# Query and key blocks of 512 rows, output products on 32 tiles, DMA transposes and an unscaled ternary weight in a windowed attention layer

### What is the reference?

```python
xn = layernorm(x)                                   # over the 1,024 columns
q, k, v = xn @ w_q + b_q, xn @ w_k + b_k, xn @ w_v + b_v
# 16 heads of 64; row s sees the keys s-3 .. s+3 that exist (kernel 7)
scores = einsum('bhsd,bhskd->bhsk', q, k_win) / 8
out = einsum('bhsk,bhskd->bhsd', softmax(scores), v_win)
scale = max(mean(abs(weight)), 1e-5)
tern = clip(round(weight / scale), -1, 1)
y = x + out @ w_o + b_o + xn @ (tern * scale).T
```

### Which lines change?

Tiles of x are now 33 of 128 rows that do not overlap, and xnt is one ring of 1,536 columns for each group of 128 features, with the first 128 columns repeated at its end. Windows of 122 queries stay for scores, softmax and values, but they are read as slices of the rings; queries and keys are projected in eight blocks of 512 rows into rings of 1,024 columns (the first 128 repeated), and the last six keys by themselves (k_rest). The attended values go into a ring of 512 columns, from which the output product is made on 32 tiles of 128 rows, as the ternary product is. The transposes of the softmax weights and of all tiles of x but the first five are DMA transposes issued by SyncE. The ternary weight holds -1, 0 and 1: the attended values are divided by scale and the value bias added when they leave PSUM, on VectorE and not on ScalarE as before, and the sum is multiplied by scale in the last addition; bias_row is gone. Projections share three PSUM banks. The weights arrive in another layout, one semaphore per quarter, keys first. The order of work in a window is new, and values are made two windows ahead.

```diff
-ROWS = TQ * (NW - 1) + KW + 3
+NT = 32
+NX = 33
+ROWS = 128 * NX
+PT = 5
+RX = 1536
+RK = 1024
+RA = 512
+PX, PK = RX + 128, RK + 128
 NEG = -1.0e30
...
-        xnt = [sb(f"xnt{k}", 8 * BW * KW, BF16) for k in range(3)]
-        qt = [sb(f"qt{k}", 8 * BW * TQ, BF16) for k in range(2)]
-        kt = [sb(f"kt{k}", 8 * BW * KW, BF16) for k in range(2)]
-        v_sb = [sb(f"v{k}", H, BF16) for k in range(2)]
-        x_sb = [sb(f"x{k}", H, F32) for k in range(NX)]
...
+        xnt = sb("xnt", 8 * PX, BF16)
+        qt = sb("qt", 8 * PK, BF16)
+        kt = sb("kt", 8 * PK, BF16)
...
+        att = sb("att", 8 * RA, BF16)
...
+        p_p, p_s, p_f, p_a = ps("p_p", 1536), ps("p_s", 1024), ps("p_f", 1024), ps("p_a", 512)
...
+        def weight_load(n, d):
+            q.dma("gpsimd", f"{n}{d}", lambda e: e.dma_start(
+                w_b[n][:, 2048 * d:2048 * d + 2048], w_h[n][128 * d:128 * d + 128, :]), (n, d))
...
+        def to_columns(j):
+            q.need("sync", ("xn", j))
+            if j >= 12:
+                i = j - 12
+                q.need("sync", ("f", i), ("v", min((128 * i + 127) // TQ, NW - 1)), ("qk", i // 4))
+            elif j >= 9:
+                q.need("sync", ("tern", 3), ("tern", 4))
+            col = 128 * (j % 12)
+            q.dma("sync", f"t{j % 2}", lambda e: e.dma_start_transpose(
+                xnt3[:, :, col:col + 128], xn[j % 2][:, :]), ("xt", j))
+            if j >= 12 and j % 12 == 0:
+                q.dma("sync", "tm", lambda e: e.dma_start_transpose(
+                    xnt3[:, :, RX:RX + 128], xn[j % 2][:, :]), ("xm", j))
+                q.point[("xt", j)] = q.point[("xm", j)]
+                q.point[("xs", j)] = (f"t{j % 2}", q.count[f"t{j % 2}"])
...
+            if n >= 3:
+                q.need("tensor", ("pev", n - 3))
+            return n, p_p[:, 512 * (n % 3):512 * (n % 3) + 512]
+        def wide(src, n):
+            return w_b[src][:, :].rearrange("p (a k n) -> p a k n", a=1024 // n, k=8, n=n)
...
+        def ring_copy(eng, dst3, c, b, f, key):
+
+            at = 512 * b % RK
+            if at == 0 and b:
+                q.do(eng, lambda e: f(e, dst3[:, c, RK:RK + 128], slice(0, 128)))
+            q.do(eng, lambda e: f(e, dst3[:, c, at:at + 512], slice(0, 512)), key)
...
         def q_job(b, c):
             n, bank = next_bank()
-            nw = nwin(b)
-            q.need("tensor", ("w", "wq"), *[("xnt", BW * b + w) for w in range(nw)])
+            q.need("tensor", ("wq", c // 2))
+            for j in range(4 * b, 4 * b + 5):
+                tile_ready("tensor", j)
+            lo = 512 * b % RX + 3
             for k in range(8):
                 q.do("tensor", lambda e, k=k: e.matmul(
-                    bank[:, 0:TQ * nw],
-                    w_b["wq"][:, k * H + 128 * c:k * H + 128 * c + 128],
-                    block_cols(b, k)[:, 0:nw, 3:3 + TQ],
-                    start=(k == 0), stop=(k == 7)), ("pj", n) if k == 7 else None)
+                    bank, wide("wq", 256)[:, c // 2, k, 128 * (c % 2):128 * (c % 2) + 128],
+                    xnt3[:, k, lo:lo + 512], start=(k == 0), stop=(k == 7)),
+                    ("pj", n) if k == 7 else None)
             q.need("scalar", ("pj", n), "bq8")
-            if b >= 2:
-                q.need("scalar", ("s", BW * (b - 2) + BW - 1, 1))
-            q.do("scalar", lambda e: e.activation(
-                qt[b % 2][:, c * BW * TQ:c * BW * TQ + TQ * nw], bank[:, 0:TQ * nw], AF.Identity,
-                bias=bq8[:, c:c + 1], scale=0.125), ("pev", n))
+            ring_free("scalar", b)
...
+        def k_rest():
+
+            n, bank = next_bank()
+            tile_ready("tensor", 32)
+            for c in range(8):
+                for k in range(8):
+                    q.do("tensor", lambda e, c=c, k=k: e.matmul(
+                        bank[:, 8 * c:8 * c + 6], wide("wk", 256)[:, c // 2, k, 128 * (c % 2):128 * (c % 2) + 128],
+                        xnt3[:, k, 4096 % RX:4096 % RX + 6], start=(k == 0), stop=(k == 7)),
+                        ("pj", n) if c == 7 and k == 7 else None)
+            q.need("vector", ("pj", n))
+            q.do("vector", lambda e: e.tensor_tensor(
+                kt3[:, :, RK:RK + 6], bank[:, 0:64].rearrange("p (c n) -> p c n", c=8, n=8)[:, :, 0:6],
+                bias[:, 8:16][:, :, None].broadcast_to([128, 8, 6]), ALU.add), ("pev", n))
+            q.point["k_rest"] = q.point[("pev", n)]
...
+        def to_keys(i, hf):
+            q.need("sync", ("en", i, hf))
+            q.need("sync", ("av", i - 1, hf) if i >= 1 else ("tern", 7))
+            q.dma("sync", f"e{hf}", lambda e: e.dma_start_transpose(et[hf], en[hf][:, :]), ("et", i, hf))
...
         def att_evict(i, hf):
+            q.need("vector", ("av", i, hf), "bvs")
+            lo, n = TQ * i % RA, min(TQ, OWN - TQ * i)
+            free = (TQ * i + n - 1) // 128 - RA // 128
+            if free >= 0:
+                q.need("vector", ("o", free))
+            else:
+                q.need("vector", ("tern", 5), ("tern", 6))
+            src = p_a[:, 0:4 * TQ].rearrange("p (c n) -> p c n", c=4, n=TQ)
+            cuts = [(0, min(n, RA - lo))] + ([(RA - lo, n)] if lo + n > RA else [])
+            for a, z in cuts:
+                at = (lo + a) % RA
+                q.do("vector", lambda e, a=a, z=z, at=at: e.scalar_tensor_tensor(
+                    att3[:, 4 * hf:4 * hf + 4, at:at + z - a], src[:, :, a:z], wab[:, 10:11],
+                    bvs[:, 4 * hf:4 * hf + 4][:, :, None].broadcast_to([128, 4, z - a]),
+                    ALU.mult, ALU.add), ("att", i, hf))
...
+        def f_proj(t):
...
+            lo = 128 * t % RX + 3
...
+        def o_proj(t):
+            i, lo = last_window(t), 128 * t % RA
+            q.need("tensor", *[("wo", d) for d in range(4)], ("att", i, 0))
...
+        def out_add(t):
+            q.need("vector", ("o", t), ("xrb", t))
+            q.do("vector", lambda e: e.scalar_tensor_tensor(
+                xr[t % NR][:, :], p_f[:, :], wab[:, 9:10], xr[t % NR][:, :], ALU.mult, ALU.add), ("out", t))
...
-        def bias_row():
-            q.need("tensor", ("w", "wo"), "bvb", "wthr")
...
+        need_by = {b: min(n for n in range(NW) if block_of(n) >= b) for b in range(2, 8)}
+        pairs = {}
+        for b in range(2, 8):
+            for c in range(8):
+                pairs.setdefault(need_by[b] - 5 + c // 2, []).append((b, c))
+        done_tile = {last_window(t): t for t in range(NT)}
+        ahead = {last_window(j - 12): j for j in range(12, NX)}
+        waiting = []
         for s in range(NW):
+            n, j, t = s + 1, ahead.get(s), done_tile.get(s)
+            qk = pairs.get(s, [])
+            for w in waiting:
+                out_add(w)
+                store(w)
+                xr_load(w + NR)
+            waiting = []
             if n < NW:
                 scores(n, 0)
                 mask_max(n, 0)
+            if s + 2 < NW:
+                v_job(s + 2, 0)
+                v_job(s + 2, 1)
+            if n < NW:
                 exps(n, 0)
+                scores(n, 1)
+            if not qk:
+                if n < NW:
+                    add_mask(n, 1)
+                att_v(s, 0)
+                att_evict(s, 0)
+                if n < NW:
+                    row_max(n, 1)
+            elif n < NW:
+                mask_max(n, 1)
+            for b, c in qk[:1]:
+                q_job(b, c)
+                k_job(b, c)
+            if qk:
+                att_v(s, 0)
+                att_evict(s, 0)
             if n < NW:
                 weights(n, 0)
+                to_keys(n, 0)
+                exps(n, 1, range(4))
+            for b, c in qk[1:]:
+                q_job(b, c)
+                k_job(b, c)
             if n < NW:
                 exps(n, 1, range(4, 8))
+            if t is not None:
+                f_proj(t)
+            if j is not None:
+                stats(j)
+            if qk:
+                if n < NW:
+                    weights(n, 1)
+                if j is not None:
+                    normalise(j)
+                    to_columns(j)
+                    x_load(j + NS)
+                att_v(s, 1)
+                att_evict(s, 1)
+                if n < NW:
+                    to_keys(n, 1)
+            else:
+                att_v(s, 1)
+                att_evict(s, 1)
+                if n < NW:
+                    weights(n, 1)
+                    to_keys(n, 1)
+                if j is not None:
+                    normalise(j)
+                    to_columns(j)
+                    x_load(j + NS)
+            if s == 28:
+                k_rest()
+            if t is not None:
+                o_proj(t)
+                xr_bias(t + 1)
+                waiting.append(t)
```

More of the change, by code:

```diff
@@ L15 @@
 H = 1024
-NH = 16
 NC = 8
@@ L78, in build_program @@
     q = Queues()
[L79 to L82, removed]
+    NS, NR, NV = 3, 3, 4
```

(187 more changed lines are left out.)

449 lines of the change are left out of this document (149 added, 300 removed).

### What does the profiler show before the change?

The page is one execution under the profiler, slowest core; times in us unless marked ns, Lnnn a source line. Parts: engine busy times, 40 slices in busy tenths (PEclk is TensorE's granted clock), DMA queues, the critical chain, the costliest instruction groups (busy, mean ns, idle before and its releaser), DMA issues.

```text
span 809.1 us, 13208 instructions; the slowest of 8 cores (792.4 to 809.1 us)
## 1 busy us (share of the span) xinstructions
PE 729.5 (90%) x4706; PEld 397.9 (49%) x4706; DVE 488.6 (60%) x616; ACT 386.5 (48%) x1415; POOL 92.2 (11%) x54
## 2 busy tenths in 40 slices
PE   0497686999999999999999999999999999999997
PEld 0253233555545555555555555555555555566654
DVE  2433569667555666666666666666666655566673
ACT  1264214554543445555555555544444454465452
POOL 3002003111100111111111111100121111111100
PEclk9999886888888999999999999999999999999999
DMA  8989604222121122222221222222211111111211
GB/s 190 217 222 215 104 1 156 79 77 91 66 77 43 60 78 78 77 78 78 77 76 64 70 77 77 78 78 78 75 53 53 51 51 52 51 52 52 70 32 40
DMA packets 20913, 66.63 MB, mean 82 GB/s; under 512 B 2672, under 2 KB 2800, under 8 KB 20848
## 3 DMA queue, kind: packets, MB, share of 16 engines
q1 hardware_dynamic: 16496, 57.40, 21.9%
q0 software_dynamic: 4352, 8.39, 6.6%
HBM read 57.39 MB, written 16.78 MB: 92 GB/s over the span
## 4 chain that ended last, share of the span: by engine, by line
PE 45%; ACT 20%; DVE 19%; issue 8%; DMA 6%; SPq 1%; DVEq 0%; POOL 0%; ACTq 0%; POOLq 0%
ACT sm L338 13%; PE p_p L237 11%; PE p_p L255 9%; PE p_p L281 7%; PE p_f L407 7%; PE p_f L396 6%; DVE sm L323 4%; DVE bst L172 3%; DVE nmx L330 3%; DVE xr L429 3%; DMA x<-x 3%; ACT xnt L216 2%; DMA wst<-wft 2%; DVE en L349 2%; PE p_t L358 2%
## 5 line engine op out<-in xcount | busy, mean ns | idle before, releaser
L338 ACT ACTIVATE sm<-sm,nmx 122x128 f32<-122x128 f32 x544 | 211.4, 393 | 33.3 <-DVE nmx L330 28.6
L237 PE MATMUL p_p<-xnt,wq_b 128*128 128x488 bf16 (+1 forms) x576 | 131.9, 375 | 29.7 <-ACT qt L245 28.5
L423 POOL TENSOR_TENSOR xr<-xr,brow 122x1024 f32<-122x1024 f32 (+1 forms) x34 | 80.4, 2367 | 612.1 <-DMA xr<-x 612.1
L264 DVE TENSOR_SCALAR kt<-p_p,bias_sb 128x512 bf16<-128x512 f32 (+1 forms) x72 | 51.9, 720 | 140.1 <-PE p_p L255 140.1
L255 PE MATMUL p_p<-xnt,wk_b 128*128 128x512 bf16 (+1 forms) x576 | 131.3, 373 | 0.0
L281 PE MATMUL p_p<-wv_b,xnt 128*128 128x512 bf16 x544 | 130.1, 395 | 0.0
L396 PE MATMUL p_f<-wft_b,xnt 128*122 128x512 bf16 x544 | 129.8, 394 | 0.2 <-DVE xr L429 0.2
L407 PE MATMUL p_f<-wo_b,att 128*122 128x512 bf16 x544 | 127.6, 389 | 0.0
L338 ACT ACTIVATION_READ_ACCUMULATOR sm<-sm,nmx 122x1 f32 x544 | 104.2, 192 | 0.0
L237 PEld LDWEIGHTS p_p<-xnt,wq_b 128*128 128x128 bf16 x576 | 55.5, 100 | 89.4 <-issue 40.1
L245 ACT ACTIVATE qt<-p_p,bq 128x488 bf16<-128x488 f32 (+1 forms) x72 | 46.0, 638 | 103.3 <-PE p_p L237 103.3
(11 more groups left out here) (55 smaller groups left out, 439.5 us busy)
## 6 DMA issues: line engine op xcount, KB each, us to landing
x<-x SPq DMA_DIRECT2D x34, 512.0 KB, 4.0
xr<-x SPq DMA_DIRECT2D x34, 512.0 KB, 4.5
out<-xr SPq DMA_DIRECT2D x33, 448.0 KB
wq_b<-wq POOLq DMA_DIRECT2D x4, 512.0 KB, 17.3
wk_b<-wk POOLq DMA_DIRECT2D x4, 512.0 KB, 31.7
xr<-wft SPq DMA_DIRECT2D x4, 512.0 KB, 9.7
wv_b<-wv POOLq DMA_DIRECT2D x4, 512.0 KB, 15.0
wo_b<-wo POOLq DMA_DIRECT2D x4, 512.0 KB, 25.2
```

The lines of the kernel that those rows point to most:

```text
L237: q.do("tensor", lambda e, k=k: e.matmul(bank[:, 0:TQ * nw], w_b["wq"][:, k * H + 128 * c:k * H + 128 * c + 128], block_cols(b, k)[:, 0:nw ...
L264: q.do("vector", lambda e: e.tensor_scalar(kt[b % 2][:, c * BW * KW:c * BW * KW + KW * nw], bank[:, 0:KW * nw], bias[:, 8 + c:9 + c], None ...
L338: q.do("scalar", lambda e, h=h: e.activation(sm[hf][0:TQ, KW * h:KW * h + KW], sm[hf][0:TQ, KW * h:KW * h + KW], AF.Exp, bias=nmx[hf][0:TQ ...
L423: q.do("gpsimd", lambda e: e.tensor_tensor(xr[i % NR][0:n, :], xr[i % NR][0:n, :], brow[0:n, :], ALU.add), ("xrb", i))
```

### How fast was the old version?

| | before |
|---|---|
| median of 3 runs | 812.63 us (810.93 to 842.12) |
| profiled execution: span of the slowest core | 809.1 us (cores 792.4 to 809.1) |
| TensorE matmul (PE) busy | 729.5 us, 90% |
| TensorE weight load (PEld) busy | 397.9 us, 49% |
| VectorE (DVE) busy | 488.6 us, 60% |
| ScalarE (ACT) busy | 386.5 us, 48% |
| GpSimd (POOL) busy | 92.2 us, 11% |
| moved by DMA | 66.63 MB, mean 82 GB/s |

### What was predicted before the run?

The prediction took TensorE to bound the long middle and loads the start. Savings summed to 89 us off 812.6, giving 723; with 5 us given back it predicted 728 us, 8 times in 10 between 700 and 768.

### Did it help?

New time over old: 0.9013, so faster.

The kernel after takes 732.45 us (728.86 to 733.34, 4 executions), the kernel before 814.32 us in the same comparison; the ratio is 0.9013, 95% interval 0.8982 to 0.9044.

What follows compares the result with a forecast made beforehand.

Steps and rivals of the forecast that it cites:

- TensorE sets the pace of a window: Long middle of the kernel: TensorE, busy 80.97 of 85 us, sets the pace, so work leaving it shortens the kernel.
- The transposes of the softmax weights: Windows: eight transposes hold TensorE 0.43 us, twice per window, 34 windows; taking them off it saves 29 us.
- The third projection bank: Some 15 windows: a third bank ends TensorE's wait of 0.94 us on the query's eviction, saving 14 us.
- The start: Before the first window: stays bound by loads; weights in column pieces bring it from 126 to about 118 us, saving 8.
- the bias row: Bias row work that goes away, saving 4 us.
- two output tiles fewer: Output tiles: two fewer, each with an output product of 3.6 us and a ternary one as large, saving 14 us.
- half a block of queries and keys: Query and key projections: last half block goes (14 us), wider queries cost 5, a rest of keys 2; saves 7 us.
- 29 tile transposes: Normalised tiles: transposes of 29 of 34 leave TensorE, each eight holding it 0.43 us, saving 13 us.
- The clock of 0.81 from 160 to 225 us should stay: From 160 to 225 us: the granted clock of 0.81 stays about as it is.
- The way to the other side: Windows: some 96 DMA transposes in one queue, over 8 us each, bind it; kernel near 900 us; slower chance 0.08.
- the 5 us given back: Windows without queries and keys: VectorE keeps most of its work and TensorE does not, so 5 us of savings are returned.

### Why was the prediction right in its number and wrong in half of its terms?

The forecast was 728 us by a sum of savings on TensorE, and 732.5 us were measured (before: 814.3 us in the same comparison). The main cause of the gain is one that the forecast did not have: in the kernel before, TensorE's second query product of each window waited for an eviction that stood behind the layer norm on ScalarE. The new order of work ends that, and only then does work taken from TensorE shorten a window.

1. "TensorE sets the pace of a window" was false for the kernel before. It was busy for 95% of the time there, but a window's 21.4 us was a loop through ScalarE, VectorE and TensorE: ScalarE's Ln and Exp of the layer norm stood ahead of the query's eviction and waited for VectorE's statistics, and those for the softmax weights and the output addition. With nothing changed but these two instructions of 0.29 us, put behind the eviction, a window took 20.2 us and the kernel 791 us against 811 (775 against 800 to 806 us where no core ran at a lower clock).

2. The transposes of the softmax weights were forecast at 29 us, as work taken from TensorE. Done by DMA alone in the kernel before they gave a ratio of 0.995 (0.989 to 1.001): TensorE's wait for the query's eviction rose from 18.2 to 38.9 us in the middle of the run. With the layer norm's Ln and Exp behind the eviction as well, they brought the kernel from 775 us to between 752 and 755 us where no core ran at a lower clock, 0.84 us per window, against the 0.86 of the forecast. So the price per window was right; the condition, that the loop is broken, was missing from the forecast, and the change happened to fulfil it with its new order: statistics and Ln now come after the window's evictions. That was luck. Put back on TensorE in the new order, with two projection banks, the transposes cost 31 us, near the 29, but only 9 of them in the 24 windows from window 4 to window 28, where the forecast's price asks for 21; TensorE had idle time there that took the rest.

3. The order and the DMA transposes together are most of the measured gain: put into the kernel before, without the rest, they took it from 811 to 759 us, 52 of the about 80 us (ratio 0.9385 against 0.9013 for the whole change); where no core ran at a lower clock, from 800 to 806 us down to 752 to 755. The opposite run, the kernel after with Ln and Exp ahead of the evictions again, was not made.

4. The third projection bank was forecast at 14 us, for ending TensorE's wait of 0.94 us. With two banks in the new order the kernel took 745 to 746 us, 13 us more. The number holds, the reason does not: that wait was due to the order on ScalarE and vanished in the kernel before, which has two banks, when Ln and Exp were moved. The third bank ends shorter waits that the new order would have (9.5 us in 23 times in the middle of the run), and some 5 of the 13 us lie ahead of the windows, where the forecast had none of it.

5. The start was forecast 12 us shorter: 8 because loads bind it and the weights come in better order, and 4 for the bias row. It became 7 us longer (134.2 us to the second window's scores against 127.0), of which 3.6 us are the values of that window, made earlier now. The DMA transposes of tiles 5 and 6, issued beside the weight loads, took 22 and 40 us, ScalarE waited for them with the query evictions queued behind, and TensorE stood for 12 and 19 us. With tiles 5 to 8 transposed by TensorE the windows began at 101.9 us and the kernel took 697.7 us: this one step costs the change 35 us. The forecast used the stretch's DMA rate and did not ask who waits for a transfer that is issued among the bulk loads of the weights.

6. The rest was not run alone: two output tiles fewer (14 us), half a block of queries and keys (7 us), the bias row (4 us), 29 tile transposes (13 us). For the tiles the trace gives a check: the one of these 24 windows that makes no output tile took 12.0 us where the others take 19.6, 7.6 us beside the 7.2 forecast for each. The tile transposes cannot be seen: a window takes 19.6 us in the mean, while the kernel before with the layer norm's two instructions moved and the softmax weights transposed by DMA has 19.4 us and still transposes its tiles on TensorE. That kernel has TensorE busy for 84.95 of 85 us, the kernel after for 81.2 to 84.3. VectorE comes near there: it is busy for 63 to 68 of 85 us in most of these windows, and TensorE waits for it 8.7 us in 12 times ahead of the output product.

7. "The clock of 0.81 from 160 to 225 us should stay" did not hold: the profiled execution of the kernel after has 1.00 there. But other cores of the kernel before had 1.00 as well, and executions of it in which all had took about 10 us less (800 to 806 us against 809 to 816). Four executions of the kernel after are too few to say that it escapes the lower clock for good: the same kernel with two banks had cores at 0.93 in two of four executions (758.6 and 758.9 us). Up to 10 us of the gain may be that. The kernel after has a lower clock at the start instead: 0.73 from 60 to 100 us, where TensorE stood.

8. The way to the other side, a queue of DMA transposes at over 8 us each, did not come: in the windows they land in 3.1 us (median), and from 160 to 650 us no wait of TensorE is put down to them.

9. That the sum was off by only 4 us is luck. In the two profiled executions the start is 19 us worse than forecast (7 longer, not 12 shorter), and from window 1 on the kernel gained 85 us where the forecast's other terms, less the 5 us given back, make 72. Against these 13 us more stand some 12 us of lower clock on the profiled core of before and 4 us of values that moved into the start; without them the other terms came out some 3 us short together, which hides that single terms were wrong both ways.

### What carries over to other kernels?

A TensorE that is busy for 95% of a stretch can still be held by a loop: before counting its saved work as time, ask of the wait that is left (here 1 us per window) whether it will grow by what is taken away, and follow it through the order of the engine that ends it. A total that comes out as forecast proves a price only if the time lies in the stretches where the price was to be paid. Where an engine takes its work in order, a small instruction that waits for another engine should stand behind, not ahead of, an eviction that frees a bank. And a transfer that is quick in the steady state has to be priced again where bulk loads run, above all if an in-order engine waits for its buffer.

### What did the runs show of the hardware?

A DMA transpose of 128x1024 bf16 (256 KB) landed in 3.1 us, beside 3.5 to 4.4 us for plain transfers of 512 KB: about 85 GB/s against 119 to 150 by the time from issue to landing. The load on the DMA engines shows it better. With the softmax weights' 68 transposes added to the kernel before and nothing else, the packets of its main queue took 36.1% of 16 engines for 796.8 us in place of 21.9% for 809.1 us, and moved 75.23 in place of 57.40 MB: an estimate from these is about 160 GB/s for the transposes beside about 320 GB/s for the plain transfers. The page of the kernel after counts 105,744 packets under 512 B against 2,672 before, about 1,000 per transpose. Beside the weight loads the same transfer took up to 39.7 us. The Trainium skill, "DMA: Bandwidth & Descriptors", section "Queues, rings and completion order", says that a DMA engine takes turns between its queues packet by packet. That would fit, since a transpose has so many small packets to get through against large ones; no run here isolates it.

VectorE's multiplication into the softmax weights, 1.23 us by itself, took over 3 us where GpSimd's addition had begun just ahead of it. The timelines of GpSimd, VectorE and TensorE in the kernel after (start, us, work, [idle before it]):

```profile
669.69 2.35 POOL L470 TENSOR_TENSOR xr<-xr,brow 128x1024 f32<-128x1024 f32 x1 [11.63 <-DMA xr<-x]
```

```profile
669.93 3.19 DVE L393 TENSOR_TENSOR en<-sm,rec 128x1024 bf16<-128x1024 f32 x1 [0.17 <-DVE rec L389]
...
674.16 1.23 DVE L393 TENSOR_TENSOR en<-sm,rec 128x1024 bf16<-128x1024 f32 x1 [0.17 <-DVE rec L389]
```

```profile
674.03 1.89 PE L451 MATMUL p_f<-wo_b,att 128*128 128x512 bf16 x8 [1.94 <-DVE rec L389]
```

The addition ends at 672.04 us, and the multiplication 1.1 us later, about its own length: it waited. Over the run its mean is 1,703 ns against 1,251 ns in the kernel before, and in this window without queries and keys, 14.1 us long, 1.9 us of it reach TensorE. The Trainium skill, "SBUF — State Buffer", section "Who interferes with whom", says that a VectorE instruction with two SBUF inputs contends with a GpSimd instruction that reads SBUF, that the lock on the shared ports is exclusive, and that issue order decides who blocks. The trace agrees: GpSimd began 0.24 us ahead, and VectorE took 3.19 us in place of 1.23.

A clock below 1.00 came with a standing TensorE at the start (0.73 in 40 us with 19.7 us of work) and also, on some cores of the kernel before, with a busy one (0.81 in 65 us with 63.5 us of work). Both are read as means over a mix of its two levels, 1.2 GHz (0.5) and 2.4 GHz (1.00). Why the second happens on some cores and not on others is left open.
